# Three of the eight mask tiles of a group moved from DVE to POOL in an attention kernel that masks by an exact threshold

## The chip, the cores and the metric

The kernel runs on one core of a Trainium2 chip. The metric is the device time of one execution in microseconds. A core has five engines that run their own instruction streams and meet at semaphores: PE (matrix products), DVE (vector operations), ACT (activation functions), POOL (GpSimd) and SP, which here only starts transfers. PE writes PSUM and POOL reads and writes only SBUF.

## What is computed

An attention block with sparsified scores, followed by a gated feed-forward block, over 16 batches of 1024 rows and 256 columns, 8 heads of 32. Cut to what matters:

```
q, k, v = heads of layernorm(x) @ Wq + bq, ... Wk + bk, ... Wv + bv
scores = einsum('bhnd,bhmd->bhnm', q, k) / sqrt(hd)
threshold = top_k(scores, N/2)[..., -1:]           # the 512th largest of each row's 1024
scores = where(scores < threshold, -1e9, scores)
attn = softmax(scores); out = einsum('bhnm,bhmd->bhnd', attn, v)
x = x + out @ Wo + bo
x = x + ffn(layernorm(x))
```

So for each of the 128 groups (16 batches times 8 heads) the kernel finds one threshold for each of 1024 rows and adds a large negative number wherever the score is below it.

## The kernel before

Three stages follow each other: `project` (q, k, v), `attend` (the attention of the 128 groups), `finish` (output product and feed-forward). Only `attend` is touched.

A group is 1024 x 1024 scores, cut in T = 8 tiles of 128 rows by 1024 columns. `attend` is a software pipeline: `iteration(k)` works on the scores of group k+1, refines the threshold of groups k and k-1, and masks and multiplies group k-2. The order on each engine is written out by hand; the program unrolls six iterations in a loop of 20 rounds, with a few outside it. On each engine one iteration is, in its own order:

- DVE: `drop(0)` to `drop(3)` (L1006: mask tiles `M[:, t, :]`, 128x1024 in bf16, -1e20 where the score in `Z` is below `thr`); `reduce_flag` (L915 to L919), which reduces `miss` to one number that says whether the fast search failed for some row; `drop(4)` to `drop(7)`; `evacuate(0)` and `evacuate(1)` (L1016: scores from PSUM `ps_s` to `Z`); reading of the flag, and only where it is set an exact search (`exact_counts`, L923); then the semaphore `exact` (L1080). Then `evacuate(2)` to `(5)`, and, mixed with `evacuate(6)` and `(7)`, eight times `turn_y` (L1022) and `rank` (L1027, the eight largest of a row), which give `near` (L1109).
- POOL: `miss` (L712 to L718, after ACT's last `third` count), start values `tneg` and `hstep` (L724, L725), a wait for `exact`, then from L731 on scale factors and eight `distances` (L705, tile `Y[t % 4]`). `distances(t)` waits for `rank(t - 4)`, since `Y` has four buffers. Between them lie a Newton step (L759 to L777), which waits for ACT's `second` counts, and L789 to L799, which waits for all eight evacuations. At the end `thr` (L826, L828), which waits for `near`.
- ACT: 24 counts (L845: `second`, `first`, `third`, eight each) with 16 exponentials (L868) and a copy (L875) between them.
- PE: `scores(0)`, `scores(1)`, `distance(0)`, `distance(1)`, `distance(2)`, and then alternately `scores(t)`, `distance(j)` and `products(t)`. `distance(j)` (L1151 to L1156) makes half a row tile of the transposed scores and adds the mask to it through a product with the identity. j even takes tiles 0 to 3 of `M`, j odd tiles 4 to 7. So `distance(0)` waits for four mask tiles and `distance(1)` for all eight, and `scores(2)` stands in PE's queue behind `distance(1)`.

Of the kernel before, what the change touches and what calls it, by code (L numbers as in the profile page):

```python
# [7 lines left out]
ALU = mybir.AluOpType  # L8
# [7 lines left out]
T = N // P  # L16
# [4 lines left out]
NB = N // HALF  # L21
# [15 lines left out]
FAR = 1e20  # L37
# [423 lines left out]
def attend(nc, qs, ks, vs, att):  # L461

    ctx = ExitStack()
    with ctx:
# [99 lines left out]
        thr_ready = sem("thr_ready")  # L564
        m_ready = sem("m_ready")
        aug_ready = sem("aug_ready")
        augT_done = sem("augT_done")
# [9 lines left out]
        PAIRS = T  # L577
        CNT = 3 * T
        UNROLL = 6
        FIRST = 6  # L580
# [91 lines left out]
        def _(pool):  # L672
# [21 lines left out]
            def iteration(k, par, z, steady=False):  # L694
# [25 lines left out]
                if do_a:  # L720
# [5 lines left out]
                    pool.drain().then_inc(p0_ready, 1)  # L726

                if do_c:
                    pool.wait_ge(exact, k)
# [91 lines left out]
                if do_c:  # L821
                    pool.wait_ge(near_ready, k)
                    if steady or k >= 3:
                        pool.wait_ge(m_ready, T * (k - 2))
                    pool.sem_inc(passed_pool, 1)
                    nc.gpsimd.tensor_tensor(near_z[:, :], near[:, :], unscale[:, :], ALU.mult)  # L826
                    pool.drain()
                    nc.gpsimd.tensor_tensor(thr[old][:, :], near_z[:, :], tref[:, :], ALU.add)  # L828
                    pool.drain().then_inc(thr_ready, 1)  # L829
# [68 lines left out]
        def _(dve):  # L898
# [4 lines left out]
            def iteration(k, par, z, steady=False):  # L903
# [105 lines left out]
                def evacuate(t):  # L1009
                    dve.wait_ge(s_done, T * (k + 1) + t + 1)  # L1010
                    if t == 0:
                        dve.wait_ge(a_loaded[old], turn(k, par, 1, 16 * (LOADS + 1)) + 16 * (LOADS + 1))

                        if steady or k >= 0:
                            dve.wait_ge(aug_ready, k + 1)
                    nc.vector.tensor_scalar(zn[:, t, :], ps_s[t % 2][:, :], shift_in[old][:, t:t + 1], None,  # L1016
                                            ALU.add, ALU.max, accum_out=top[:, t:t + 1]).then_inc(evac_done, 1)
# [25 lines left out]
                if do_d:  # L1043
                    for t in range(4, T):
                        drop(t)
# [70 lines left out]
        def _(pe):  # L1116
            pe.wait_ge(made, 1)

            def iteration(k, par, z, steady=False):
# [18 lines left out]
                def distance(j):  # L1138
# [3 lines left out]
                    if j == 0:  # L1142
                        pe.wait_ge(d_loaded[par], turn(k, par, -2, 16 * (LOADS + 1)) + 16 * (LOADS + 1))
                        pe.wait_ge(rows_loaded[par], turn(k, par, -2, 16 * AUGS) + 16 * AUGS)
                    if j < NB:
                        pe.wait_ge(m_ready, T * g + T // NB * (nh + 1))
                    if j >= DB:
# [395 lines left out]
```

## Time and profile before

| what | us |
|---|---|
| median of 3 runs | 7081.14 |
| lowest and highest | 7074.29, 7083.96 |
| profiled execution, its own time | 7096.82 |
| its span in the profile | 7095.1 |
| `attend` in it, about | 1000 to 6210 |

In the rows below the times are microseconds from the span's start unless marked ns. A row of the timeline gives start, duration, engine, line, operation, what is written and read, how many instructions, and in brackets how long the engine had been idle before and what released it. Consecutive equal instructions are one row with a count. "issue" is time in which the engine waited for nothing that the profile shows, and POOLq or DVEq is the other engine's sequencer, that is a semaphore raised behind its work.

### The profile page before, as it was taken

The numbers are of one execution on the slowest core, as the hardware profiler recorded it, in microseconds if no ns is written. First come the engines' busy times: TensorE is split into PE (matmuls) and PEld (weight loads), VectorE is DVE, ScalarE is ACT, GpSimd is POOL, SyncE is SP. The second block draws the span as 40 slices with busy tenths as digits, with TensorE's granted clock in tenths as the row PEclk, the third lists the DMA queues.
The fourth block names the chain that finished last, engine by engine and source line by source line (L and its number), as shares of the span: only waits on it lengthen the run. The fifth ranks groups of instructions, "written<-read, shape, count | busy, mean of one in ns | idle before, by whom it ended". The sixth has DMA issues, their size and how long they took to land. (4 is left out here: it accounts for less than half of the span.)

```text
span 7095.1 us, 107159 instructions
## 1 busy us (share of the span) xinstructions
PE 5055.0 (71%) x24588; PEld 2384.5 (34%) x24972; DVE 5119.8 (72%) x8152; ACT 5100.3 (72%) x8932; POOL 3480.5 (49%) x6900
## 2 busy tenths in 40 slices
PE   6777737776677777766777777677776777747666
PEld 3444413332232332322323332233332332325455
DVE  4334448787787787778878777878787787757776
ACT  3333359898898898888989898899998998822222
POOL 2222236665565665655556565556665665511121
PEclk9888968888888888888888888888898888878788
DMA  2233221211121121111211211121211211122231
GB/s 78 97 100 101 85 62 52 56 48 46 46 57 46 47 57 47 47 46 46 58 46 47 57 46 46 50 54 50 55 52 46 53 51 46 39 69 89 81 90 59
DMA packets 417891, 416.53 MB, mean 59 GB/s; under 512 B 201936, under 2 KB 269520, under 8 KB 416976
## 3 DMA queue, kind: packets, MB, share of 16 engines
q1 hardware_dynamic: 416976, 407.28, 20.4%
q14 instruction: 701, 5.74, 0.3%
q8 instruction: 214, 3.51, 0.2%
HBM read 287.84 MB, written 118.49 MB: 57 GB/s over the span
## 5 line engine op out<-in xcount | busy, mean ns | idle before, releaser
L845 ACT ACTIVATE sign_out<-Z,tneg 128x1024 bf16<-128x1024 f32 x3072 | 3516.9, 1147 | 301.0 <-DVE Z L1016 236.5
L1016 DVE TENSOR_SCALAR_CACHE_REDUCE Z<-ps_s,shift_in 128x1024 f32<-128x1024 f32 x1024 | 1299.8, 1280 | 657.9 <-PE ps_s L1134 599.4
L705 POOL TENSOR_SCALAR Y<-Z,y_scale,y_bias 128x1024 f32<-128x1024 f32 x1024 | 1401.7, 1376 | 214.3 <-issue 177.8
L868 ACT ACTIVATE PR<-ps_d 128x512 f32<-128x512 f32 x2048 | 1214.9, 593 | 336.3 <-PE ps_m L1167 188.6
L1167 PE MATMUL ps_m<-PR,v_in 128*64 128x512 f32 x4096 | 1164.3, 648 | 349.2 <-ACT PR L868 349.2
L1151 PE MATMUL ps_d<-qa,ka 128*128 128x512 bf16 x1915 | 824.0, 430 | 744.9 <-DVE M L1006 605.5
L1027 DVE MAX8 cand<-Y 128x8 f32<-128x1024 f32 x1024 | 1235.3, 1216 | 0.0
L1134 PE MATMUL ps_s<-kb,qb 128*128 128x512 bf16 x2048 | 884.9, 432 | 351.3 <-DVE Z L1016 192.7
L1156 PEld LDWEIGHTS ps_d<-identb,M 128*128 128x128 bf16 x8192 | 707.3, 108 | 602.4 <-issue 208.7
L1022 DVE TENSOR_SCALAR Y<-Y 128x1024 int32<-128x1024 int32 x1024 | 767.9, 750 | 195.4 <-POOL Y L705 195.4
L1156 PE MATMUL ps_d<-identb,M 128*128 128x128 bf16 x8192 | 883.3, 236 | 0.0
L1153 PE MATMUL ps_d<-qb,kb 128*128 128x512 bf16 x2048 | 872.3, 426 | 11.7 <-DVE M L1006 3.7
L1132 PE MATMUL ps_s<-ka,qa 128*128 128x512 bf16 x1797 | 787.3, 438 | 28.9 <-DVE Z L1016 28.7
L1006 DVE TENSOR_SCALAR M<-Z,thr 128x1024 bf16<-128x1024 f32 x1024 | 700.7, 748 | 134.4 <-POOLq L829 72.6
L1151 PEld LDWEIGHTS ps_d<-qa,ka 128*128 128x128 bf16 x2048 | 211.7, 103 | 1411.7 <-ACT PR L868 495.4
L845 ACT ACTIVATION_READ_ACCUMULATOR sign_out<-Z,tneg 128x1 f32 x3072 | 609.4, 198 | 49.5 <-issue 49.5
L1132 PEld LDWEIGHTS ps_s<-ka,qa 128*128 128x128 bf16 x2048 | 226.1, 110 | 883.1 <-DVE Z L1016 429.0
L731 POOL TENSOR_SCALAR below<-e 128x8 f32<-128x8 f32 x128 | 30.4, 237 | 964.6 <-DVEq L1080 964.6
L1167 PEld LDWEIGHTS ps_m<-PR,v_in 128*64 128x64 f32 x4096 | 208.9, 139 | 563.3 <-ACT PR L868 483.0
L1474 PE MATMUL f_pj<-f_wo,f_aT 128*128 128x256 f32 x512 | 150.5, 466 | 291.4 <-DVE f_aT L1337 291.4
L1435 ACT ACTIVATE f_kact<-f_pj 128x512 f32<-128x512 f32 x64 | 38.3, 598 | 371.4 <-PE f_pj L1497 371.4
L1134 PEld LDWEIGHTS ps_s<-kb,qb 128*128 128x128 bf16 x2048 | 226.1, 110 | 182.0 <-issue 81.5
(177 smaller groups left out, 6145.0 us busy)
## 6 DMA issues: line engine op xcount, KB each, us to landing
qa<-q_parts SPq DMA_DIRECT2D x512, 128.0 KB
ka<-k_parts SPq DMA_DIRECT2D x256, 128.0 KB
ka<-k_parts SPq DMA_DIRECT2D x512, 64.0 KB
qb<-q_parts SPq DMA_DIRECT2D x256, 128.0 KB
kb<-k_parts SPq DMA_DIRECT2D x512, 64.0 KB
att<-oT SPq DMA_DIRECT2D x256, 128.0 KB, 2.4
q_parts<-p_qp SPq DMA_DIRECT2D x96, 256.0 KB
k_parts<-p_kp SPq DMA_DIRECT2D x96, 256.0 KB
```

Of the source, the lines that this page charges most:

```text
L705: nc.gpsimd.tensor_scalar(Y[t % YRING][:, :], zo[:, t, :], y_scale[:, t:t + 1], y_bias[:, t:t + 1], ALU.mult, ALU.add).then_inc(y_ready, 1)
L845: nc.scalar.activation(sign_out[t % 2][:, :], source[:, t, :], ACT.Sign, bias=at[:, t:t + 1], scale=BELOW, accum_out=acc[r][:, t:t + 1]).t ...
L868: nc.scalar.activation(PR[j % PRING][:, :], ps_d[j % DB][:, :], ACT.Exp, scale=SCALE).then_inc(exp_done, 1)
L1016: nc.vector.tensor_scalar(zn[:, t, :], ps_s[t % 2][:, :], shift_in[old][:, t:t + 1], None, ALU.add, ALU.max, accum_out=top[:, t:t + 1]).th ...
L1022: nc.vector.tensor_scalar(y, y, TURN_BITS, None, ALU.bitwise_xor).then_inc(turned_y, 1)
L1027: nc.vector.max(cand[:, t, :], Y[t % YRING][:, :]).then_inc(ranked, 1)
L1132: nc.tensor.matmul(ps_s[t % 2][:, s], qa[new][:, t * P:(t + 1) * P], ka[new][:, s], start=True, stop=False)
L1134: last = nc.tensor.matmul(ps_s[t % 2][:, s], qb[new][:, t * P:(t + 1) * P], kb[new][:, s], start=False, stop=True)
L1151: nc.tensor.matmul(ps_d[j % DB][:, :], ka2[par][:, t * P:(t + 1) * P], qa2[par][:, s], start=True, stop=False)
L1153: nc.tensor.matmul(ps_d[j % DB][:, :], kb2[par][:, t * P:(t + 1) * P], qb2[par][:, s], start=False, stop=False)
L1156: last = nc.tensor.matmul(ps_d[j % DB][:, i * P:(i + 1) * P], M[:, nh * (T // NB) + i, t * P:(t + 1) * P], identb[:, :], start=False, stop ...
L1167: last = nc.tensor.matmul(ps_m[h * COLS:(h + 1) * COLS, :], v_in[par][:, t, :], PR[(NB * t + h) % PRING][:, :], start=(t == 0), stop=(t == ...
```

## The change

POOL makes mask tiles 5, 6 and 7, and DVE makes 0 to 4. POOL does it after `hstep` and before its wait for `exact`. The new semaphore `m_pool_ready` counts POOL's tiles and `m_ready` now DVE's five. PE's `distance(1)` waits for both, DVE's `evacuate(5)` for POOL's tiles (it overwrites the tile that POOL reads).

```diff
+        MD = 5
+        MP = T - MD
...
+                if do_d:
+
+                    if steady or k > 2:
+                        pool.wait_ge(d_done, BLK * (k - 2))
+                    pool.sem_inc(passed_pool, 1)
+                    for t in range(MD, T):
+                        nc.gpsimd.tensor_scalar(M[:, t, :], Z[(z + 1) % 3][:, t, :], thr[par][:, t:t + 1], -FAR, ALU.is_lt,
+                                                ALU.mult).then_inc(m_pool_ready, 1)
+
                 if do_c:
                     pool.wait_ge(exact, k)
...
-                        pool.wait_ge(m_ready, T * (k - 2))
+                        pool.wait_ge(m_ready, MD * (k - 2))
...
+                    if t == MD and (steady or k >= 2):
+                        dve.wait_ge(m_pool_ready, MP * (k - 1))
...
                 if do_d:
-                    for t in range(4, T):
+                    for t in range(4, MD):
                         drop(t)
...
-                    if j < NB:
-                        pe.wait_ge(m_ready, T * g + T // NB * (nh + 1))
+                    if j == 0:
+                        pe.wait_ge(m_ready, MD * g + T // NB)
+                    if j == 1:
+                        pe.wait_ge(m_ready, MD * (g + 1))
+                        pe.wait_ge(m_pool_ready, MP * (g + 1))
```

POOL's instructions before, from the end of `miss` in an iteration that masks a group:

```order
L715 TENSOR_TENSOR miss_sq<-e 128x8
L717 TENSOR_SCALAR miss<-miss_sq 128x8
L724 TENSOR_SCALAR tneg<-shift_in 128x8
L725 TENSOR_SCALAR hstep<-shift_in 128x8
L731 TENSOR_SCALAR below<-e 128x8
L732 TENSOR_SCALAR inc<-p 128x8
```

And the same place of the changed kernel:

```order
L719 TENSOR_TENSOR miss_sq<-e 128x8
L721 TENSOR_SCALAR miss<-miss_sq 128x8
L728 TENSOR_SCALAR tneg<-shift_in 128x8
L729 TENSOR_SCALAR hstep<-shift_in 128x8
L738 TENSOR_SCALAR M<-Z,thr 128x1024 x3
L744 TENSOR_SCALAR below<-e 128x8
L745 TENSOR_SCALAR inc<-p 128x8
```

The three mask tiles stand between `hstep` and the first instruction that follows the wait for `exact`.

DVE's instructions before, from the masks to the reading of the flag (the masks `M` are L1006, the evacuations L1016):

```order
L1006 TENSOR_SCALAR M<-Z,thr 128x1024 x4
L915 TENSOR_REDUCE bad_col<-miss 128x1
L917 STREAM_TRANSPOSE bad_row<-bad_col 128x32
L919 TENSOR_REDUCE bad_int<-bad_row 128x1
L1006 TENSOR_SCALAR M<-Z,thr 128x1024 x4
L1016 TENSOR_SCALAR Z,top<-ps_s,shift_in 128x1024 x2
L910 TENSOR_LOAD bad_int x4
```

And in the changed kernel:

```order
L1019 TENSOR_SCALAR M<-Z,thr 128x1024 x4
L928 TENSOR_REDUCE bad_col<-miss 128x1
L930 STREAM_TRANSPOSE bad_row<-bad_col 128x32
L932 TENSOR_REDUCE bad_int<-bad_row 128x1
L1019 TENSOR_SCALAR M<-Z,thr 128x1024
L1031 TENSOR_SCALAR Z,top<-ps_s,shift_in 128x1024 x2
L923 TENSOR_LOAD bad_int x4
```

One mask tile is left behind the flag, and the two evacuations and the flag's reading follow it directly. PE's instructions stand as before; only what `distance(0)` and `distance(1)` wait for has changed.

## Rows read from the trace of the kernel before

**Rows 1.** The page: busy time by engine, its share of the span, instructions.
```profile
PE 5055.0 (71%) x24588; PEld 2384.5 (34%) x24972; DVE 5119.8 (72%) x8152; ACT 5100.3 (72%) x8932; POOL 3480.5 (49%) x6900
```

**Rows 2.** Waits of 1050 to 6200 us: total, times, longest.
```profile
POOL below L731 <- DVEq L1080: 953.8, 126, 26.0
PE ps_d L1151 <- DVE M L1006: 573.4, 242, 4.5
DVE Z L1016 <- PE ps_s L1134: 529.6, 568, 2.1
```

**Rows 3.** Tile Y: ns min/median/max of one, and what its engines waited for.
```profile
L705 POOL TENSOR_SCALAR Y<-Z,y_scale,y_bias x1024: 1196/1206/1752, 997.6 to 6212.0; 128x1024 f32<-128x1024 f32 x171
L1022 DVE TENSOR_SCALAR Y<-Y x1024: 667/692/1620, 1000.0 to 6213.8; 128x1024 int32<-128x1024 int32 x171
...
L923 DVE TENSOR_SCALAR_CACHE_REDUCE Y<-Z,p x88: 1278/1279/1282, 1742.2 to 5994.1; 128x1024 f32<-128x1024 f32 x88
...
  POOL Y L705: 195.4, 137
```

**Rows 4.** Timeline of group A, 3026 to 3040 us: masks, flag, first evacuations.
```profile
3026.28 1.15 ACT L845 ACTIVATE sign_out<-Z,tneg 128x1024 bf16<-128x1024 f32 x1
3026.68 2.74 DVE L1006 TENSOR_SCALAR M<-Z,thr 128x1024 bf16<-128x1024 f32 x4 [0.62 <-POOLq L829]
3030.28 0.16 DVE L915 TENSOR_REDUCE bad_col<-miss 128x1 f32<-128x8 f32 x1 [0.87 <-POOLq L718]
3030.86 0.23 POOL L725 TENSOR_SCALAR hstep<-shift_in 128x8 f32<-128x8 f32 x1
3030.91 2.73 DVE L1006 TENSOR_SCALAR M<-Z,thr 128x1024 bf16<-128x1024 f32 x4
3033.70 0.61 PE L1151 MATMUL ps_d<-qa,ka 128*128 128x512 bf16 x1 [3.21 <-DVE M L1006]
3036.23 0.47 PE L1132 MATMUL ps_s<-ka,qa 128*128 128x512 bf16 x1
3036.99 0.24 POOL L731 TENSOR_SCALAR below<-e 128x8 f32<-128x8 f32 x1 [5.90 <-DVEq L1080]
3037.39 1.28 DVE L1016 TENSOR_SCALAR_CACHE_REDUCE Z<-ps_s,shift_in 128x1024 f32<-128x1024 f32 x1 [1.34 <-PE ps_s L1134]
```

**Rows 5.** Timeline of group A, 3050 to 3066 us: distances, ranks, threshold.
```profile
3050.46 1.22 DVE L1027 MAX8 cand<-Y 128x8 f32<-128x1024 f32 x1
3051.64 3.41 POOL L705 TENSOR_SCALAR Y<-Z,y_scale,y_bias 128x1024 f32<-128x1024 f32 x2 [0.37 <-issue]
3058.79 0.75 DVE L1022 TENSOR_SCALAR Y<-Y 128x1024 int32<-128x1024 int32 x1 [1.86 <-POOL Y L705]
```

**Rows 6.** Timeline of group B, 3065 to 3078 us.
```profile
3065.57 2.74 DVE L1006 TENSOR_SCALAR M<-Z,thr 128x1024 bf16<-128x1024 f32 x4 [0.69 <-POOLq L829]
3068.99 0.23 POOL L725 TENSOR_SCALAR hstep<-shift_in 128x8 f32<-128x8 f32 x1
3069.11 2.73 DVE L1006 TENSOR_SCALAR M<-Z,thr 128x1024 bf16<-128x1024 f32 x4
3071.90 0.61 PE L1151 MATMUL ps_d<-qa,ka 128*128 128x512 bf16 x1 [1.89 <-DVE M L1006]
3077.40 0.38 PE L1132 MATMUL ps_s<-ka,qa 128*128 128x512 bf16 x1
```

**Rows 7.** DVE's timeline at the end of group B.
```profile
3097.26 0.74 DVE L1022 TENSOR_SCALAR Y<-Y 128x1024 int32<-128x1024 int32 x1 [0.86 <-POOL Y L705]
```

**Rows 8.** Stretches of groups A and B: busy time by engine, granted clock (PEclk).
```profile
core 0: us, PE busy (x) PEld busy (x) DVE busy (x) ACT busy (x) POOL busy (x), PEclk, DMA share, GB/s
3026.68:3065.57 38.89, 30.39 (x163) 12.58 (x164) 31.34 (x49) 37.36 (x68) 24.40 (x52) 0.92 0.21 56
3065.57:3104.03 38.46, 29.21 (x151) 12.34 (x155) 31.07 (x49) 33.86 (x63) 24.74 (x52) 0.83 0.18 49
```

**Rows 9.** The lines view of POOL, shapes apart: two other large operations.
```profile
L231 POOL TENSOR_TENSOR p_qp<-p_qrest,p_qp 128x2048 bf16<-128x2048 f32 x16 | 70.0, 4375 | 54.1 <-ACT p_qp L362 54.1
...
L683 POOL MEMSET qb<- 64x1024 bf16 x4 | 3.8, 948 | 0.8 <-issue 0.5
```

More of the change, by code:

```diff
@@ L565, in attend @@
         m_ready = sem("m_ready")
+        m_pool_ready = sem("m_pool_ready")
         aug_ready = sem("aug_ready")
```

## The prediction

> **What bounds the kernel now.** I read the page first. No engine is full: DVE and ACT are each busy for 72% of the span, PE for 71%, POOL for 49% [rows 1]. So the time is set by a loop of waits, and the list of waits says which. Inside `attend` three are large: POOL 953.8 us for `exact` (DVE), PE 573.4 us for mask tiles (DVE), DVE 529.6 us for scores (PE) [rows 2]. The first is POOL's pause, the stretch into which the change puts its tiles. The second is where the change may hurt.
>
> Then the timeline of two plain neighbouring groups, A and B, the reader counting from the first mask tile. A lasts 38.89 us, B 38.46 [rows 8]. In A:
> - masks 0 to 3 start at 3026.68, the flag's reduction at 3030.28 after 0.87 us of waiting for `miss`, masks 4 to 7 at 3030.91. PE starts `distance(1)` at 3033.70 after 3.21 us without masks; POOL leaves the wait for `exact` at 3036.99; `evacuate(2)` starts at 3037.39, after 1.34 us without scores [rows 4].
> - near the end DVE waits 1.86 us for `Y` tile 6 of POOL [rows 5]. In B that wait is 0.86 us [rows 7].
>
> So two chains run from the masks to the next threshold. **Chain P**: masks, two evacuations, `exact`, then POOL's distances, the last ranks, `thr`. **Chain S**: masks, `distance(1)`, `scores(2)` behind it in PE's queue, the evacuations that wait for scores, the ranks. P ends last; S arrives earlier by DVE's wait at `turn_y`. The sum of that wait over the kernel is 195.4 us [rows 3], which over 128 groups is 1.53 us a group. That is all the slack S has.
>
> **The change, part by part.**
>
> *DVE gives up three tiles.* Four take 2.73 us [rows 4], so one is 0.68 and three 2.05. In a plain group `exact` would come 2.05 us earlier, at 3034.94 in A and, with the same count, as much earlier in B.
>
> *POOL gains three tiles.* No row shows this operation on POOL. The nearest is `Y`, the same engine, the same instruction kind, 128x1024 f32 read, two arithmetic steps: median 1206 ns [rows 3]. Below it lies the memset of 64x1024, 948 ns, which reads nothing; above it the two-input subtraction that writes bf16, 4375 ns for 2048 columns, 2.19 us for 1024 [rows 9]. I take 1.2, since the mask reads one tile as `Y` does; bounds 0.95 and 2.19. Three tiles: 3.6 us, bounds 2.85 and 6.6.
>
> *When they start.* In A `hstep` ends at 3030.86 + 0.23 = 3031.09. The drain and the next semaphore cost the 0.37 us that stand ahead of L705 as "issue" [rows 5]: 3031.46. DVE's mask 4 runs until 3030.91 + 0.68 = 3031.59, and I let POOL start then. End: 3031.6 + 3.6 = 3035.2. In B: 3068.99 + 0.23 + 0.37 = 3069.59, mask 4 until 3069.11 + 0.68 = 3069.79 [rows 6], end 3073.4.
>
> *Chain P.* POOL's tiles end 0.3 us after the new `exact`, so POOL goes on at 3035.2 + 0.1 instead of 3036.99: 1.7 us gained.
>
> *Chain S.* `distance(1)` now needs POOL's tile 7. A: 3035.26 instead of 3033.70 (before it started 0.06 us after the last mask); B: 3073.45 instead of 3071.90 [rows 4, 6]. That is 1.55 us later in both. `scores(2)` is queued behind it, and DVE's evacuations 2 to 7 and all ranks behind that; ACT's second exponential waits for `distance(1)` too. From there PE is the pace of this stretch (DVE waits for its scores), so I carry the 1.55 us through undiminished.
>
> *Where they meet.* In A DVE would be ready for `turn_y(6)` at 3058.79 - 1.86 = 3056.93, now at 3058.48, against 3058.79: 0.3 us gained. In B it was ready at 3096.40, now 3097.95, against 3097.26: 0.7 us lost. POOL cannot run far ahead and help, since `distances(5)` waits for `rank(1)`: that starts at 3050.46 in A [rows 5], ends 1.2 us later, and moves to 3053.2, past the 3052.8 at which POOL begins that tile today (half of 3.41 us after 3051.64). Over all groups: 1.55 lost less 1.53 of slack, 0.0. But the slack is unevenly spread, groups such as B have half of it, and a longest single wait lifts the sum; I count +0.1.
>
> *Feedback.* ACT is later by the same amount, so its last `third` count ends later against the next mask. In A it ended at 3026.28 + 1.15 = 3027.43, 0.75 us after the masks began, and `miss` was already the last to come (0.87 us) [rows 4]. Then `miss`, the flag, `hstep`, POOL's tiles and `distance(1)` are all later again. In A-like groups some 0.6 us of the 1.55 comes through, in B-like ones little: +0.3 on average, an estimate from these two groups.
>
> *Clock.* PE's matrix products take 0.61 us at the head of `distance(1)`, at the lower of its two clock levels (1.2 GHz), and 0.38 at the upper (2.4 GHz), which comes in A within `scores(2)` at 3036.23 (a 0.47), in B only at 3077.40, 5.5 us after `distance(1)` [rows 4, 6]; the granted clock over the group is 0.92 against 0.83 [rows 8]. The slack is 1.86 in A and 0.86 in B: while P was last that difference cost nothing, as B was not the longer group. PE now idles 1.55 us longer ahead of `distance(1)`. If a tenth of the groups change from A's kind to B's it costs 0.1 us a group: +0.1.
>
> *Groups with the exact search.* 88 counts at eight a group are 11 groups [rows 3]. There `exact` comes some 20 us later (the longest wait is 26.0 against 5.9 [rows 2, 4]), POOL's tiles are hidden, and everything waits for DVE, so DVE's 2.05 us count, less the feedback: 1.6 us times 11 is 18 us gained.
>
> *Sum.* 0.1 + 0.3 + 0.1 = 0.5 us lost in each of the other 117 groups is 58 us; less 18 is 40 us. The profiled execution took 7096.8 us in its own time and would take 7137; it lies 15.7 above the median of the runs, so the median goes from 7081 to **7121 us**, 0.6% slower. `project` and `finish` are untouched.
>
> *A rule against the change.* Row first: a mask tile is 0.68 us on DVE, and the like of it 1.2 on POOL. The Trainium skill (GPSIMD Engine Reference, Engine selection) says that elementwise work belongs on VectorE, GpSimd being about half as fast for two-input operations, but roughly at line rate for those with one input. At line rate, 1024 columns at 1.2 GHz, a tile would be an estimated 0.85 us by that page and the sum would turn into a gain of about 80 us. The 1206 ns of `Y`, also one input, speak against it.
>
> **The rivals.**
> 1. *The wait moves into S* (the forecast): 7121.
> 2. *The two cancel.* The slack of 1.53 us is met by 1.55, the clock costs nothing, the feedback is caught by POOL's earlier finish and by the end of DVE's masks, which block POOL's small steps today. Between 0 and 0.2 us a group are left against the 18: 7063 to 7086, say 7075.
> 3. *Faster.* If POOL's tile costs 0.95 us as the memset does, its tiles end 0.75 earlier: -0.25 a group, 29 us, and 18 more: 7034. The same sign follows if DVE's `turn_y`, 667 ns free and up to 1620 beside POOL [rows 3], loses its blocked time because POOL is ahead. It decides where `distance(1)` comes less than about 1.5 us later. Against it: nothing in `Y` is as short as 0.95 (minimum 1196).
> 4. *The locks get worse.* Two `Y` tiles took 3.41 us beside `turn_y` [rows 5] against 2.4 free. The Trainium skill (SBUF — State Buffer, Who interferes with whom) says that whichever of the two begins holds the shared pair for the whole instruction. POOL paced by `rank` starts each tile when DVE starts the next `turn_y`, so each could cost what the pair shows, 0.5 us, on two or three tiles now on S: 1.2 a group more, 140 us: 7260.
> 5. *POOL's tile is slow*, 2.19 us as the bf16 row: 3.0 us a group more, 351 us: 7470.
>
> **How the numbers follow.** Chances: forecast 0.50, cancel 0.20, faster 0.14, locks or a stronger feedback 0.11, slow tile 0.05. The change surely does what it says, since the order shows the moved tiles. The forecast's own range is 7090 to 7180: its 0.5 us may be 0.25 or 1.0. The whole range, with the cancelling case and part of the faster and of the lock case, is 7045 to 7215. A measurement of this kernel tells 0.2%, 14 us, from no change: slower than 7095 is the forecast less its lower edge, the locks and the slow tile, 0.63; faster than 7067 is rival 3 and the lower part of 2, 0.19; within it 0.18.
>
> **What would show it.** Mask tiles on POOL of 1.2 us; POOL's wait for `exact` from 954 us to near that of the 11 searches; PE's wait ahead of `distance(1)` from 3.2 to 4.8 us in a group like A and to 3.4 in one like B; DVE's wait at `turn_y` for POOL near zero; the wait of `reduce_flag` up; groups of 39.2 to 39.4 us. It is wrong if `distance(1)` starts less than 1 us later, or if POOL still ends last.

## The result and the profile after

| | before | after |
|---|---|---|
| median of 4 runs, us | 7082.55 | 8136.54 |
| lowest and highest | 7074.29, 7088.09 | 8135.08, 8138.3 |
| ratio, 95% interval | | 1.1489 [1.1469, 1.1509] |

The change costs 1054 us, where 40 were forecast. The sign was right, and the time lies far outside the range. The page after, busy time by engine, answers to [rows 1]:

```profile
PE 5151.2 (63%) x24588; PEld 2397.3 (29%) x24972; DVE 4850.8 (60%) x7768; ACT 5108.0 (63%) x8932; POOL 4743.3 (58%) x7284
```

DVE is 269 us lighter, as its 384 tiles of 0.68 us would have it. POOL is 1263 us heavier, though, and 384 tiles of 1.2 us are only 461. POOL's new line in the view of lines, and the same tile's statistic (minimum, median, maximum in ns), say why:

```profile
L738 POOL TENSOR_SCALAR M<-Z,thr 128x1024 bf16<-128x1024 f32 x384 | 1435.3, 3738 | 71.3 <-issue 38.4
L738 POOL TENSOR_SCALAR M<-Z,thr x384: 3701/3702/4267, 1026.5 to 7260.2; 128x1024 bf16<-128x1024 f32 x192
```

A mask tile takes POOL 3.70 us, 5.4 times what DVE needs and 3.1 times what `Y` takes on POOL. The waits of `attend`, 1050 to 7200 us (total, times, longest), stand to [rows 2] as follows:

```profile
DVE Z L1031 <- PE ps_s L1149: 1840.6, 592, 13.3
PE ps_d L1169 <- POOL M L738: 1502.0, 125, 12.6
ACT PR L881 <- PE ps_d L1174: 1230.1, 260, 10.6
POOL Y L709 <- DVE cand L1042: 533.0, 234, 3.1
POOL below L744 <- DVEq L1095: 147.7, 11, 14.1
DVE bad_col L928 <- POOLq L722: 70.3, 125, 0.9
```

POOL's wait for `exact` is gone but for the 11 groups with a search, as the change meant. In its place PE waits 12.0 us a group for POOL's masks (1502.0 / 125), and DVE and ACT wait behind PE.

Some rows of the timeline of one plain group after the change, against [rows 4]. Columns are start, duration, engine, line, operation, tiles, count, and in brackets the idle time before it with what ended it:

```profile
3032.10 2.74 DVE L1019 TENSOR_SCALAR M<-Z,thr 128x1024 bf16<-128x1024 f32 x4 [0.66 <-POOLq L842]
...
3036.00 0.74 DVE L1019 TENSOR_SCALAR M<-Z,thr 128x1024 bf16<-128x1024 f32 x1
3036.55 11.38 POOL L738 TENSOR_SCALAR M<-Z,thr 128x1024 bf16<-128x1024 f32 x3 [0.37 <-issue]
3047.98 0.61 PE L1169 MATMUL ps_d<-qa,ka 128*128 128x512 bf16 x1 [12.17 <-POOL M L738]
3052.47 1.28 DVE L1031 TENSOR_SCALAR_CACHE_REDUCE Z<-ps_s,shift_in 128x1024 f32<-128x1024 f32 x1 [13.32 <-PE ps_s L1149]
...
3064.32 1.19 POOL L709 TENSOR_SCALAR Y<-Z,y_scale,y_bias 128x1024 f32<-128x1024 f32 x1 [2.75 <-DVE cand L1042]
3073.22 0.75 DVE L1037 TENSOR_SCALAR Y<-Y 128x1024 int32<-128x1024 int32 x1 [0.85 <-POOL Y L709]
```

POOL's tiles start 4.45 us after the first mask, where the forecast had them (4.92 in A, 4.22 in B). They take 11.38 us instead of 3.6. `distance(1)` starts 0.05 us after the last of them, 15.88 us after the first mask against 7.02 in A. From there everything behind PE is late. The last row holds a second lesson: DVE still waits 0.85 us at `turn_y(6)`, although the chain over `distance(1)` is now 9 us behind.

The stretch of this group (busy time by engine, granted clock, DMA share), against [rows 8]:

```profile
3032.10:3080.04 47.94, 30.21 (x158) 12.48 (x160) 29.22 (x46) 35.96 (x66) 33.99 (x55) 0.82 0.16 43
```

Two quantities are followed below, each a mean over the plain groups (about 97 of the 128, those without a search and not at the turn of the loop), worked out from the timelines and counted from the first mask tile: the start of `distance(1)`, and POOL's first row behind the wait for `exact`. The third is the period from one first mask to the next.

| kernel | `distance(1)` | behind `exact` | period |
|---|---|---|---|
| before | 6.65 | 9.88 | 38.87 |
| two quick tiles on POOL | 7.28 | 9.76 | 39.26 |
| three quick tiles on POOL | 7.78 | 9.78 | 39.76 |
| one real tile on POOL | 8.54 | 9.79 | 40.55 |
| three real tiles (the change) | 15.9 | 15.90 | 47.87 |
| three spare real tiles, PE not waiting | 7.23 | 15.95 | 45.20 |

The period grows by 9.0 us. Times 117 groups without a search that is 1053 us, the whole loss. (The 18 groups at the turn of the loop went from 41.39 to 50.45, also by 9.1. The 11 with a search went from 58.80 to 58.26.)

### The profile page after: what moved, and what is told of

It is laid out like the page before. It is cut to its first block and busy times, and to the rows that moved or that the text cites. A ratio compares the mean times of both kernels' runs of the same rounds, so it can differ in the third digit from the quotient of the medians.

```text
span 8135.6 us, 107800 instructions
## 1 busy us (share of the span) xinstructions
PE 5151.2 (63%) x24588; PEld 2397.3 (29%) x24972; DVE 4850.8 (60%) x7768; ACT 5108.0 (63%) x8932; POOL 4743.3 (58%) x7284
## 5 line engine op out<-in xcount | busy, mean ns | idle before, releaser
L709 POOL TENSOR_SCALAR Y<-Z,y_scale,y_bias 128x1024 f32<-128x1024 f32 x1024 | 1330.9, 1305 | 682.3 <-DVE cand L1042 533.0
L738 POOL TENSOR_SCALAR M<-Z,thr 128x1024 bf16<-128x1024 f32 x384 | 1435.3, 3738 | 71.3 <-issue 38.4
L1185 PE MATMUL ps_m<-PR,v_in 128*64 128x512 f32 x4096 | 1198.7, 666 | 349.5 <-ACT PR L881 349.5
L1149 PE MATMUL ps_s<-kb,qb 128*128 128x512 bf16 x2048 | 937.1, 458 | 250.0 <-issue 109.7
L1174 PE MATMUL ps_d<-identb,M 128*128 128x128 bf16 x8192 | 869.9, 234 | 0.0
L1147 PE MATMUL ps_s<-ka,qa 128*128 128x512 bf16 x1797 | 819.7, 456 | 27.8 <-DVE Z L1031 27.6
L1037 DVE TENSOR_SCALAR Y<-Y 128x1024 int32<-128x1024 int32 x1024 | 733.7, 717 | 163.2 <-POOL Y L709 163.2
L1019 DVE TENSOR_SCALAR M<-Z,thr 128x1024 bf16<-128x1024 f32 x640 | 449.0, 752 | 139.2 <-POOLq L842 76.2
L227 POOL TENSOR_TENSOR p_qrest<-p_qT,p_qp 128x2048 f32<-128x2048 f32 x16 | 65.0, 4065 | 378.5 <-ACT p_qp L349 378.5
```

Source lines behind the costliest of these rows:

```text
L709: nc.gpsimd.tensor_scalar(Y[t % YRING][:, :], zo[:, t, :], y_scale[:, t:t + 1], y_bias[:, t:t + 1], ALU.mult, ALU.add).then_inc(y_ready, 1)
L738: nc.gpsimd.tensor_scalar(M[:, t, :], Z[(z + 1) % 3][:, t, :], thr[par][:, t:t + 1], -FAR, ALU.is_lt, ALU.mult).then_inc(m_pool_ready, 1)
L1147: nc.tensor.matmul(ps_s[t % 2][:, s], qa[new][:, t * P:(t + 1) * P], ka[new][:, s], start=True, stop=False)
L1149: last = nc.tensor.matmul(ps_s[t % 2][:, s], qb[new][:, t * P:(t + 1) * P], kb[new][:, s], start=False, stop=True)
L1174: last = nc.tensor.matmul(ps_d[j % DB][:, i * P:(i + 1) * P], M[:, nh * (T // NB) + i, t * P:(t + 1) * P], identb[:, :], start=False, stop ...
L1185: last = nc.tensor.matmul(ps_m[h * COLS:(h + 1) * COLS, :], v_in[par][:, t, :], PR[(NB * t + h) % PRING][:, :], start=(t == 0), stop=(t == ...
```

## The experiments

**What does the operation cost on POOL?** The changed kernel with a bench on POOL ahead of `attend`, four tiles of each of 13 forms. `is_lt` is the comparison, and `-FAR` is -1e20:

```diff
+            nc.gpsimd.memset(Z[0][:, :, 0:HALF], 1.0)
+            nc.gpsimd.memset(Z[0][:, :, HALF:N], -1.0)
+            pool.drain()
+            for i in range(4):
+                ts(M[:, i, :], Z[0][:, i, :], h, -FAR, ALU.is_lt, ALU.mult)
+            pool.drain()
...
+            for i in range(4):
+                ts(M[:, i, :], Z[0][:, i, :], h, -2.0, ALU.mult, ALU.add)
```

`h` is a column of one number per row. The others are the same with another output type, another pair of operations, one operation alone, fewer columns, and a copy.

> The changed kernel with, ahead of the attention stage and while all other engines wait, four POOL instructions each of thirteen forms on one-input tiles of 128 partitions: the mask form (is_lt against a column, times -1e20, written as bf16), the same written as f32, mult and add with a column and a number written as bf16 and as f32, mult and add with two columns (the form of Y), is_lt alone, mult alone, subtract and min written as bf16, is_lt alone as bf16, the mask form at 128 and at 8 columns, mult and add at 8 columns, and a plain copy to bf16. Theory 1, the operation itself is slow: the mask form takes 3.70 us here too, alone on the chip, and one of its parts carries it. If the comparison does, both is_lt forms with two steps and is_lt alone take over 3 us and mult and add in bf16 about 1.2. If the bf16 output does, all bf16 forms take over 3 us and is_lt to f32 about 1.2. Theory 2, company makes it slow (DVE writing the same Z, PE reading M): alone it takes about 1.2 us. Theory 3, the number as second operand makes it slow: mult and add with a number takes over 3 us and with two columns 1.2. At 8 columns theory 1 expects some 0.2 us for both forms, which would explain why the small comparisons of the profile showed nothing.

Its time was 8250.0 us, from one execution, and only its rows are used. POOL's timeline, each row four tiles. L703 is the mask form to bf16 and L706 the same to f32. L709 is multiply and add to bf16 (to f32 the four took 4.41 us too), L715 the same to f32 with two columns as operands (the form of `Y`). L718 is the comparison alone, L721 the multiplication alone, L724 subtract and minimum. L733 is the mask form and L736 multiply and add, both on 8 columns; L739 is a copy:

```profile
941.15 15.05 POOL L703 TENSOR_SCALAR M<-Z,half_c 128x1024 bf16<-128x1024 f32 x4 [0.18 <-issue]
956.37 15.04 POOL L706 TENSOR_SCALAR Y<-Z,half_c 128x1024 f32<-128x1024 f32 x4 [0.17 <-issue]
971.57 4.41 POOL L709 TENSOR_SCALAR M<-Z,half_c 128x1024 bf16<-128x1024 f32 x4 [0.17 <-issue]
...
980.73 4.73 POOL L715 TENSOR_SCALAR Y<-Z,half_c,minus_one 128x1024 f32<-128x1024 f32 x4 [0.18 <-issue]
985.63 11.30 POOL L718 TENSOR_SCALAR Y<-Z,half_c 128x1024 f32<-128x1024 f32 x4 [0.17 <-issue]
997.10 11.31 POOL L721 TENSOR_SCALAR Y<-Z,half_c 128x1024 f32<-128x1024 f32 x4 [0.16 <-issue]
1008.58 14.75 POOL L724 TENSOR_SCALAR M<-Z,half_c 128x1024 bf16<-128x1024 f32 x4 [0.17 <-issue]
...
1038.22 1.53 POOL L733 TENSOR_SCALAR M<-Z,half_c 128x8 bf16<-128x8 f32 x4 [0.17 <-issue]
1039.91 1.01 POOL L736 TENSOR_SCALAR Y<-Z,half_c 128x8 f32<-128x8 f32 x4 [0.16 <-issue]
1041.06 4.00 POOL L739 CAST M<-Z 128x1024 bf16<-128x1024 f32 x4
```

With DVE idle a mask tile is 3.76 us, so nothing that DVE does beside it makes it slow. The output's type does not matter where both were timed (mask form, multiply and add, and the comparison alone, whose four took 11.31 us to bf16). What matters is the form: multiply and add 1.10 us, with two columns 1.18, one operation alone 2.83, any other pair in this bench 3.69 to 3.76. A multiplication alone costs 2.6 times what the multiplication with an addition behind it costs. On 8 columns the two forms differ by only 0.13 us (0.38 against 0.25), so POOL's small rows of before give little hint. (Four masks of 128 columns took 3.09 us.)

A second bench, built in the same way, asks which pairs are quick.

> As the first probe, with ten other forms on POOL alone, four instructions each: subtract and mult (column, number, bf16), add and mult, mult and mult, mult and subtract, mult and max, mult and add with two numbers, mult with one number, subtract of two tiles, is_lt and add, is_lt and mult with two columns. The first probe had mult and add at 1.1 to 1.2 us a tile and every other form, one step or two, at 2.8 to 3.8. Theory 1, mult followed by add is a single special path: everything else with two steps takes about 3.7 us and mult with a number 2.8. Theory 2, any pair of plain arithmetic is quick and only comparison, min and single steps are slow: the first four forms take 1.1 to 1.2 us. Mult and add with two numbers takes 1.1 by both. The two-tile subtract takes 2.0 to 2.2 us by the rows of the first stage, which would make it quicker than a one-input single step.

Its time was 8252.54 us. L703 is subtract and multiply, L706 add and multiply, L721 multiply by a plain number:

```profile
941.93 14.76 POOL L703 TENSOR_SCALAR M<-Z,half_c 128x1024 bf16<-128x1024 f32 x4 [0.18 <-issue]
956.86 4.40 POOL L706 TENSOR_SCALAR Y<-Z,half_c 128x1024 f32<-128x1024 f32 x4 [0.17 <-issue]
...
1000.03 10.97 POOL L721 TENSOR_SCALAR Y<-Z 128x1024 f32<-128x1024 f32 x4 [0.15 <-issue]
```

Four tiles of twice multiply took 4.40 us, of multiply and add with two plain numbers 4.07, of multiply and subtract 14.75, of multiply and maximum 14.73, of comparison and add 14.76, of the mask form with two columns 15.05. Of the pairs tried, only those made of multiplications and additions are quick, in either order. The difference of two tiles is 2.31 us (four took 9.23), near the 2.19 that the prediction took as the upper bound for a mask tile: a form that says nothing of the mask's 3.70.

**One real tile on POOL.** The changed kernel with

```diff
-        MD = 5
+        MD = 7
```

> POOL makes only mask tile 7, DVE 0 to 6. One POOL tile of 3.70 us ends about where the prediction put the end of three tiles of 1.2 us (3031.6 + 3.7 = 3035.3 in group A against 3035.2), so this tests the prediction's chains without its mistake in the tile. Theory of the prediction (a slack of about 1.5 us, feedback through ACT and miss, clock): distance(1) some 1.6 us later than before against the first mask, DVE's wait for Y near zero, 0.3 to 0.7 us lost in each of 117 groups, ratio to before 1.004 to 1.012. Rival, the slack is not there and every microsecond of delay ahead of distance(1) is paid: 1.6 us times 117, 187 us, ratio 1.026. Second rival, the slack and the earlier exact absorb it: ratio 0.997 to 1.001.

Measured: 7295.44 us, 1.0303 [1.0286, 1.032], against 7082.47 of before. The tile in its group:

```profile
L738 POOL TENSOR_SCALAR M<-Z,thr x128: 3758/3859/4507, 1027.7 to 6417.6; 128x1024 bf16<-128x1024 f32 x128
3064.56 2.74 DVE L1019 TENSOR_SCALAR M<-Z,thr 128x1024 bf16<-128x1024 f32 x4 [0.74 <-POOLq L842]
3068.45 2.85 DVE L1019 TENSOR_SCALAR M<-Z,thr 128x1024 bf16<-128x1024 f32 x3
3068.93 4.44 POOL L738 TENSOR_SCALAR M<-Z,thr 128x1024 bf16<-128x1024 f32 x1 [0.37 <-issue]
3073.52 0.58 PE L1169 MATMUL ps_d<-qa,ka 128*128 128x512 bf16 x1 [5.26 <-POOL M L738]
```

A single tile on POOL costs 3%, more than the theory of the prediction (at most 1.2%) and than the rival in which every microsecond is paid (2.6%), since `distance(1)` is later than the 1.6 us that both assumed. The tile starts at the same place and ends when DVE would long have made all eight. `distance(1)` is 1.89 us later than before and the period 1.68 longer. DVE and POOL slow each other here: DVE's three masks take 2.85 us instead of 2.05, and POOL's tile a median of 3.86 instead of 3.76. Neither stands still for the other's whole instruction: no mask of DVE in the run took over 1.61 us, and POOL's tile lost 0.1 us in the median beside three masks of 0.68.

**Three quick tiles on POOL: what is left of the change if the price had been as assumed.** The changed kernel with

```diff
-                        nc.gpsimd.tensor_scalar(M[:, t, :], Z[(z + 1) % 3][:, t, :], thr[par][:, t:t + 1], -FAR, ALU.is_lt,
-                                                ALU.mult).then_inc(m_pool_ready, 1)
+                        nc.gpsimd.tensor_scalar(M[:, t, :], Z[(z + 1) % 3][:, t, :], minus_one[:, 0:1], 0.0, ALU.mult,
+                                                ALU.add).then_inc(m_pool_ready, 1)
```

It leaves out the mask of three eighths of the rows (their negated score is added instead) and keeps every wait.

> The changed kernel, in which POOL's three mask tiles are made by mult and add (minus one times the score, plus zero) instead of the comparison. This leaves out the mask for three eighths of the rows; every wait and every tile written stays. POOL's tile should fall from 3.70 to about 1.1 us, which is what the prediction had assumed (1.2), so this is the prediction's own case. The prediction expects 40 us lost, ratio 1.006. The theory after the one-tile run, that the second chain has only about 0.9 us of slack since POOL's own fifth distance tile waits for a rank, expects distance(1) 1.3 us later, 0.8 to 1.1 us lost in 117 groups and some 17 us gained in the 11 with a search: ratio 1.010 to 1.016. If the slowness of the tile is not the cause of the 1054 us, the ratio stays over 1.1.

Measured: 7195.12 us, 1.0166 [1.0149, 1.0183], against 7079.35, at the upper edge of the 1.010 to 1.016 expected.

```profile
L738 POOL TENSOR_SCALAR M<-Z,minus_one x384: 1108/1115/1546, 1028.9 to 6314.2; 128x1024 bf16<-128x1024 f32 x192
3017.61 2.74 DVE L1019 TENSOR_SCALAR M<-Z,thr 128x1024 bf16<-128x1024 f32 x4 [0.74 <-POOLq L842]
3021.40 0.19 DVE L932 TENSOR_REDUCE bad_int<-bad_row 128x1 int32<-128x32 f32 x1
3021.98 3.45 POOL L738 TENSOR_SCALAR M<-Z,minus_one 128x1024 bf16<-128x1024 f32 x3 [0.37 <-issue]
3023.37 1.28 DVE L1031 TENSOR_SCALAR_CACHE_REDUCE Z<-ps_s,shift_in 128x1024 f32<-128x1024 f32 x1
3025.49 0.61 PE L1169 MATMUL ps_d<-qa,ka 128*128 128x512 bf16 x1 [4.18 <-POOL M L738]
3027.15 0.23 POOL L744 TENSOR_SCALAR below<-e 128x8 f32<-128x8 f32 x1 [1.72 <-DVEq L1095]
```

Here the tiles cost 1.115 us, less than the 1.2 assumed, and the kernel still loses 116 us, not 40. So of the 1054 us some 938 belong to the slow form, and the rest to the exchange itself. Two things differ from the forecast. The second evacuation, DVE's last work ahead of `exact`, ends at 3024.65, yet POOL is released at 3027.15, 2.5 us later. And of the 1.13 us by which `distance(1)` is late, 0.89 arrive in the period.

**Two quick tiles.** The same with `MD = 6`.

> As the kernel with three quick tiles, but POOL makes only two (6 and 7) and DVE six. The mask is left out for a quarter of the rows. POOL is done about 6.8 us after the first mask tile instead of 7.9, so distance(1) comes at most 0.2 us later than before, inside the slack. If DVE's sixth mask tile and POOL's tiles do not hinder each other, exact comes 1.3 us earlier and 0.6 to 0.9 us are gained in a group: ratio 0.984 to 0.992. If POOL's tiles hold up DVE's masks as the one-tile run showed (three masks 2.85 us instead of 2.05), most of that gain is gone: ratio 0.995 to 1.003.

Measured: 7128.98 us, 1.0071 [1.0054, 1.0088], against 7079.35. Both expectations missed: no gain, and a loss beyond 1.003. `distance(1)` is 0.63 us late and the period 0.39 longer. The two tiles share their time with DVE's masks and take 2.86 us instead of 2.2.

**The same work on POOL, and nobody on PE waits for it.** Before, with three real mask tiles made into a buffer that only DVE's `evacuate(5)` waits for; DVE still makes all eight.

```diff
+                if do_d:
+                    for t in range(5, T):
+                        nc.gpsimd.tensor_scalar(spare[:, t - 5, :], Z[(z + 1) % 3][:, t, :], thr[par][:, t:t + 1], -FAR, ALU.is_lt,
+                                                ALU.mult).then_inc(spare_ready, 1)
...
+                    if t == 5 and (steady or k >= 2):
+                        dve.wait_ge(spare_ready, 3 * (k - 1))
```

> The kernel before, DVE making all eight mask tiles and PE waiting for them alone, while POOL makes tiles 5 to 7 in addition, in the slow form, into a spare tile that nobody reads (only evacuate(5) waits until POOL has read its input). It separates POOL's lateness from PE's wait. POOL is through some 15.5 us after the first mask instead of leaving the pause at 9.9, so the chain over POOL's distances is 5.7 us later and alone should cost 600 to 700 us, ratio 1.09 to 1.10; the rest of the 1.149 would be PE's wait for POOL's tiles. If only PE's wait matters, the ratio is 1.00 to 1.02. If POOL's long tiles hold DVE's masks 5 to 7 off for a whole tile each, distance(1) is late here too and the ratio reaches 1.15.

Measured: 7845.84 us, 1.1084 [1.1065, 1.1102], against 7079.35, just above the 1.09 to 1.10 expected.

```profile
L732 POOL TENSOR_SCALAR spare<-Z,thr 128x1024 bf16<-128x1024 f32 x384 | 1499.6, 3905 | 51.2 <-issue 26.8
DVE Y L1031 <- POOL Y L707: 869.9, 352, 11.1
```

With `distance(1)` nearly unharmed (7.23) POOL alone is late by 6.07 us, the period grows by 6.33, and DVE now waits 869.9 us at `turn_y` for POOL. No pause of DVE is put down to the spare tiles, so the added wait ahead of `evacuate(5)` is not what costs here. The slow tiles thus delay both chains: about 6.1 us over POOL itself and 9.25 over PE. The later one decides.

**Where does `exact` hang?** Before, with the semaphore raised as soon as the flag is read and found zero, ahead of the search's code, and behind the search only where it runs. The mask tiles stay on DVE.

```diff
+                    with dve.If(dve.snap(bad) < 1):
+                        dve.sem_inc(exact, 1)
                     with dve.If(dve.snap(bad) > 0):
...
-                        dve.drain()
-                    dve.drain().then_inc(exact, 1)
+                        dve.drain().then_inc(exact, 1)
```

> The kernel before, but DVE raises exact in a branch of its own ahead of the long branch of the exact search, when the flag is zero, so that it no longer jumps over the search's code first. In every run so far POOL left its pause 5.8 us on average after the flag's reduction had ended, whether DVE had its evacuations done 2 us earlier or not, while in the groups with a search its first instruction came as early as 3.16 us after it. Theory: the missing 2.6 us are the jump over the search. Then POOL leaves its pause about 2.5 us earlier (3.2 to 3.6 us after the flag), the chain over POOL is no longer last, and what is gained is the real slack of the other chain, 0.2 to 0.9 us a group: ratio 0.984 to 0.997. The prediction's reading of the slack (1.5 us) would give 0.975. If the jump is not the cause, POOL's pause and the time stay as before, ratio 1.000.

Measured: 6965.32 us, 0.982 [0.9804, 0.9836], against 7091.83, slightly better than the 0.984 to 0.997 expected.

```profile
3023.81 0.19 DVE L919 TENSOR_REDUCE bad_int<-bad_row 128x1 int32<-128x32 f32 x1
3026.88 0.24 POOL L731 TENSOR_SCALAR below<-e 128x8 f32<-128x8 f32 x1 [2.86 <-DVEq L1054]
```

POOL is released 2.9 us after the flag's reduction ends (3024.00 to 3026.88). In A it was 6.0: L731 at 3036.99 [rows 4], and the reduction's row in the trace of before,

```profile
3030.80 0.19 DVE L919 TENSOR_REDUCE bad_int<-bad_row 128x1 int32<-128x32 f32 x1
```

As means over the plain groups, from the end of that reduction to POOL's first row: 5.91 us before, 5.86 with one tile less on DVE, 5.89 with three less, 3.02 with the early semaphore. How the 5.9 us divide stands in the rows of DVE's sequencer (minimum, median, maximum in ns, then the first and last start in us). In A:

```profile
L1053 DVEq COMPARE_BRANCH  x1: 72/72/72, 3033.6 to 3033.6; - x1
L1080 DVEq DRAIN  x1: 92/92/92, 3036.7 to 3036.7; - x1
```

The flag is complete at 3030.99. Its reading and the branch on it last until 3033.7. Then the sequencer shows nothing until the drain that raises `exact`, at 3036.7, though the second evacuation had ended at 3036.05. As means: 2.7 us to the end of the branch, 2.9 from there to the drain, 0.3 to POOL's row. From branch to drain it is 2.91 us before, 2.92 with three quick tiles and 3.01 with five masks (the next run), although in these two DVE's data work had ended 2.5 and 2.7 us (medians) ahead of the drain. With the early semaphore the first branch, at 3026.6, falls through to the semaphore, and 0.03 us lie between them:

```profile
L1054 DVEq EVENT_SEMAPHORE  x1: 21/21/21, 3026.7 to 3026.7; - x1
```

So `exact` follows the flag on DVE's sequencer, through the reading of the flag (2.7 us) and then the jump over the search (2.9 us). DVE's masks and evacuations do not set it where three masks are gone, and in A they ended 0.65 us ahead of it. DVE itself still makes the jump in this version; only POOL no longer waits for it. The kernel makes no change to the arithmetic and is faster than both kernels.

**Five masks and no more.** Before, with tiles 5 to 7 of the mask left out (cleared once), which gives DVE the 2.05 us without any cost to POOL.

```diff
+            nc.gpsimd.memset(M[:, 5:8, :], 0.0)
...
-                    for t in range(4, T):
+                    for t in range(4, 5):
...
-                        pe.wait_ge(m_ready, T * g + T // NB * (nh + 1))
+                        pe.wait_ge(m_ready, 5 * g + (4 if j == 0 else 5))
```

> The kernel before with DVE making only mask tiles 0 to 4 and nobody 5 to 7 (they are zero, so three eighths of the rows are not masked); PE waits for five tiles. It is the change's relief of DVE for free: evacuations and distance(1) come 2 us earlier. The prediction, in which exact follows the evacuations, expects both chains 2.05 us shorter: 2.05 times 128, 262 us, ratio 0.963. The theory that exact hangs on DVE's sequencer (register loads and the jump over the search) and not on its data path expects POOL to leave its pause as late as before, 6.6 us after the flag's reduction begins, so that in plain groups next to nothing is gained and only the 11 groups with a search win 2 us each: ratio 0.990 to 0.998.

Measured: 7020.05 us, 0.9906 [0.989, 0.9923], against 7091.83, as the theory of the sequencer expected (0.990 to 0.998) and not as the prediction's view did (0.963). The wait for `exact` stays as it was, and DVE waits for POOL instead:

```profile
POOL below L732 <- DVEq L1081: 940.8, 128, 24.0
DVE Y L1023 <- POOL Y L706: 373.9, 242, 8.5
```

Three masks taken off DVE with nothing given for them are worth 72 us. That is about the most the change could have brought with POOL's tiles at no cost. It is 0.5 us in a plain group, where chain P alone was credited with 2.05.

**Early `exact` and late flag.** The early semaphore, and `reduce_flag` behind all eight masks.

> The kernel before with exact raised early as in the run named for it, and with the flag's reduction moved behind all eight mask tiles. distance(1) comes 1.0 to 1.3 us earlier, since neither the wait for miss nor the reduction stands ahead of masks 4 to 7; the flag comes 2.0 to 2.7 us later and the early exact gives 2.5 back. If both readings hold, the chain over PE is 1.1 us shorter, that over POOL as long as before, and the time falls by 0 to 0.3 us a group: ratio 0.991 to 1.001. By the prediction's view, in which exact follows the evacuations, it would be slower by the reduction's 0.6 us: 1.01.

Measured: 7006.5 us, 0.9884 [0.9867, 0.99], against 7091.83, where 0.991 to 1.001 was expected. The masks are done sooner, `exact` comes later: a third of the gain is lost.

**Both together.** Five masks with the early semaphore (tiles 5 to 7 of the mask are left out).

> Mask tiles 5 to 7 left out as in the run with five masks, and exact raised early. Both chains are 2.0 to 2.5 us shorter, so the gain that neither edit brings alone should appear: 1.8 to 2.2 us in a group, ratio 0.960 to 0.970. If the chain over POOL is bound by something else than exact (the Newton step's counts on ACT), it stays above 0.98.

Measured: 6740.84 us, 0.9506 [0.949, 0.9521], against 7091.83, a larger gain than the 0.960 to 0.970 expected. The wait for `exact` falls to

```profile
POOL below L732 <- DVEq L1055: 309.7, 117, 3.3
```

The two gains alone are 0.9% and 1.8%, together 4.9%. That is what two chains that end nearly together look like: shorten either one and the other sets the end. The granted clock also rises, to 0.891 from 0.852 before (0.863 and 0.866 with either edit alone). How much of the 4.9% is due to that was not separated.

**Where the flag stands.** The early semaphore with six, then five, instead of four masks ahead of `reduce_flag`, in search of a better version.

```diff
-                    for t in range(4):
+                    for t in range(6):
...
-                    for t in range(4, T):
+                    for t in range(6, T):
```

> Exact raised early, and the flag's reduction stands behind six mask tiles instead of four. With exact raised early the chain over PE is last, so what shortens it should pay: the wait for miss ahead of masks 4 to 7 (0.55 us on average, 0.87 in a group like A) is covered by two more masks, and distance(1) comes 0.4 to 0.6 us earlier; the flag comes about 1 us later and still leaves POOL's chain 1.3 us ahead of what it was. Ratio to before 0.970 to 0.980, against 0.982 with the early exact alone. If the chain over POOL is what binds again, the ratio is 0.982 to 0.990.

> As the run with six, but the reduction behind five mask tiles, 3.4 us after the first: most of the wait for miss is covered and the flag is hardly later than before. Ratio 0.972 to 0.980 by the same reading, equal to or slightly better than with six if POOL's chain has begun to count there.

Measured: 6981.02 us, 0.9854 [0.9839, 0.9869] for six and 6961.35 us, 0.9832 [0.9819, 0.9846] for five, against 7084.47. Six lies where it was expected if the chain over POOL sets the end again (0.982 to 0.990); five missed its 0.972 to 0.980. Five cannot be told from the early semaphore alone (0.982 [0.9804, 0.9836]), and the interval of six lies just above that one. DVE's wait for `miss` ahead of the flag, 26.8 us in the whole stretch with the early semaphore alone, is too small to pay for it.

## Why the prediction was wrong, step by step

- **POOL gains three tiles at 1.2 us: this step failed, and it is most of the miss.** Measured 3.70 us, above both bounds. (3.70 - 1.20) x 3 = 7.5 us a group, times 117 is 878 of the 1016 us missed; three quick tiles (1.115 us) against three real ones measure 938. Of the other 138, 76 show with the quick tiles too (116 us lost against 40 forecast), where the two failed steps below are what is left. The fault was to price an operation by "same engine, same instruction kind, one tile read, two steps". `Y` multiplies and adds, and this is the one family of pairs that POOL runs quickly. The slow-tile rival had the right mechanism with too small a price (2.19 us, 7470) and a chance of 0.05. Under it, at 3.70 us, the working would have given 7121 + 878 = 7999, and the upper bound from [rows 9] was no bound: it was one more form, not a worst one. By the Trainium skill (GPSIMD Engine Reference, Engine selection), one-input work runs roughly at line rate, which the prediction turned into 0.85 us a tile. These runs bear it out for the pairs of multiply and add (1.1 us) and for a copy (1.0 us), and contradict it for a lone multiplication (2.83) and for the comparison (2.83 alone, 3.69 to 3.76 with a second step).
- **DVE gives up three tiles, so `exact` comes 2.05 us earlier: failed.** DVE's time was given up (5119.8 to 4850.8 us busy). `exact` did not move: 9.88 before, 9.78 with three quick tiles. I took the semaphore for the end of DVE's data work, since it stands behind a drain. The flag's reading (2.7 us) and the jump over the search (2.9 us), which the trace does not count as busy, end 2.5 us later than that work once three masks are gone, and in A 0.65 us later while they are there. In a group with a search, the search's first instruction did come 2 us sooner after the flag (5.15 to 3.16 us).
- **Three tiles start when DVE's mask 4 ends: right** within 0.5 us. The reason given, that DVE would hold POOL off until then, is wrong: POOL began at 3036.55 while mask 4 ran until 3036.74.
- **`distance(1)` becomes what everything waits for: right** in kind. It is 1.13 us later with quick tiles (1.55 was forecast for tiles 0.08 us longer each) and 9.25 with real ones.
- **The slack of 1.53 us: failed.** I read it from DVE's wait at `turn_y(6)` [rows 3, 5]. That wait is not slack: it stays at 0.85 us in the group above, where the chain over PE is far behind, and in the whole kernel 163.2 us are left of 195.4 [rows 3], where the prediction expected nearly nothing. POOL's `distances(5)` waits for `rank(1)`, then POOL makes L789 to L799, then tile 6. If the ranks are late, POOL's tile 6 is late with them, and DVE waits as before. Four buffers of `Y` tie the two chains before their ends meet. In the changed kernel POOL waits 533.0 us for ranks. The sign of it was in the waits of before, in the stretch of [rows 2] (first line; the second is DVE's wait after the change):

```profile
POOL Y L705 <- DVE cand L1027: 36.2, 50, 1.9
DVE Y L1037 <- POOL Y L709: 163.2, 139, 13.4
```

Group A had none of these 50, and I reasoned from A. Of a delay of `distance(1)` about 0.2 us is absorbed, whatever its size: 0.63 gives 0.39, 1.13 gives 0.89, 1.89 gives 1.68, 9.25 gives 9.0.
- **Feedback over `miss`, +0.3: did not show.** The flag's reduction starts 3.26 us after the first mask before and 3.24 after; DVE's wait for `miss` is 70.3 us in total against 63.6.
- **Clock, +0.1: small with quick tiles, visible with slow ones.** The granted clock over the run is 0.852 before, 0.850 with two or three quick tiles and 0.804 after the change, where PE idles 12 us ahead of `distance(1)`; products there take 0.61 us, the lower level. Since DVE, ACT and PE wait for each other from there on, its share in the 9.0 us was not separated.
- **The groups with a search, 18 us gained:** 6 us measured (58.80 to 58.26 in 11 groups). With three quick tiles it is the forecast 18 (58.80 to 57.13).
- **The lock rival** is not borne out as stated. The Trainium skill (SBUF — State Buffer, Who interferes with whom) has one engine keep the other off for its whole instruction, where DVE runs in a mode that uses both ports. Beside a POOL tile of 4.44 us DVE's three masks took 2.85 instead of 2.05 us, so they ran, slowed, and POOL slowed too. The `Y` tiles, which the rival meant, did not get slower: their median is 1200 ns after the change and 1206 before.

Worked out with what the runs show, the change is: `distance(1)` later by 3 x 3.70 instead of 3 x 0.68, that is 9.06 us, some 0.2 more as the three tiles take 11.38 rather than 11.10 us in their row, less the 0.25 absorbed: 9.0 us in each of 117 groups.

What stays open: why an `exact` 2.9 us earlier is worth 1.1 us a group (127 us over 117), when only 0.2 us of a delay of the other chain is absorbed. `distance(1)` came 0.3 us earlier there as well, which can be a part of it. Both chains pass through the ring of `Y`, and single waits no longer tell them apart. Also open is what the 2.9 us of the jump consist of. The Trainium skill (Runtime: NRT & Kernel Launch, Instruction fetch mechanics) describes that a taken branch to a place out of the prefetched instructions waits for a fetch of them. The 2.9 us over a search that is hundreds of instructions long would fit that, but no run made the skipped code shorter.

## What to carry to other kernels

Before work goes to another engine, time that very operation there, at its full size and with its own pair of operations: a neighbour of the same instruction kind was wrong here by a factor of three, and a bench of a dozen forms fits into 0.1 ms of one run. Read slack where the chains first touch, buffer rings included, not only where they end, and over all groups rather than one. And when an engine waits for a flag, measure from the flag to the release: if that distance stays the same when the data work moves, the wait belongs to the sequencer, and the cure is to raise the semaphore ahead of the branch, which is worth 1.8% here.

## What the hardware showed

- POOL, 128x1024 f32 read, one scalar instruction: copy 1.00 us; multiply and add, add and multiply, multiply twice 1.10 (1.18 with two columns, 1.02 with plain numbers); one operation alone 2.83 (2.74 with a plain number); two-tile difference 2.31; comparison, subtraction, minimum or maximum in a pair 3.69 to 3.76. The output in bf16 or f32 made no difference in the three forms timed with both. At 8 columns 0.25 and 0.38.
- DVE makes the same mask tile in 0.68 us, 5.4 times as fast as POOL.
- A second step makes POOL faster: the multiplication alone takes 2.83 us, with an addition behind it 1.10.
- On DVE's sequencer 2.9 us (2.67 to 3.52 over 96 plain groups of before) pass between the branch over the search and the next instruction, and 0.03 us where a branch falls through (early semaphore). Reading the flag ahead of it costs 1.8 us for four loads.
